# Three score banks, dummy matmuls in the router, a GpSimd drain, and the query and key biases split between ScalarE and GpSimd

**Profiler page.** One profiled execution on the slowest core, in us unless ns is written; L12 is line 12 of the kernel. 1 busy time (PEld: TensorE's weight loads), 2 busy tenths in 40 slices (PEclk: granted clock), 3 DMA queues, 4 the chain that ended last, 5 costly groups with the idle time before them and its releaser, 6 DMA issues. The chain is left out here.

```text
span 1118.0 us, 22011 instructions
## 1 busy us (share of the span) xinstructions
PE 803.5 (72%) x6146; PEld 542.9 (49%) x6147; DVE 778.4 (70%) x2011; ACT 559.7 (50%) x1471; POOL 509.8 (46%) x590
## 2 busy tenths in 40 slices
PE   1588888888862876630668888866339999999950
PEld 1223333332361654420335555546218999999940
DVE  7888878888159221165758888745886878888858
ACT  2046666666722433333277887852125656565532
POOL 5623344440022677753314535412145666666634
PEclk9569999999955899965789999965559999999985
DMA  7846656653052333361000000003922222222339
GB/s 238 181 94 130 138 117 133 125 121 68 3 188 59 94 102 99 102 194 38 7 15 15 21 14 14 1 1 114 411 93 67 92 91 87 91 89 89 86 121 301
DMA packets 107016, 113.06 MB, mean 101 GB/s; under 512 B 10704, under 2 KB 97632, under 8 KB 106208
## 3 DMA queue, kind: packets, MB, share of 16 engines
q1 hardware_dynamic: 91056, 76.46, 24.6%
q0 software_dynamic: 12288, 33.57, 9.8%
q10 hardware_dynamic: 3616, 2.36, 1.0%
HBM read 76.12 MB, written 36.24 MB: 100 GB/s over the span
## 5 line engine op out<-in xcount | busy, mean ns | idle before, releaser
L547 DVE TENSOR_REDUCE a_nm<-a_psA 128x2 f32<-128x512 f32 x256 | 167.8, 686 | 41.4 <-PE a_psA L645 39.2
L491 ACT ACTIVATE a_E<-a_psB 128x512 f32<-128x512 f32 x256 | 146.1, 597 | 91.6 <-PE a_psB L680 67.2
L1867 PE MATMUL L_t_psG<-L_t_xT,L_t_wtile 128*128 128x128 f32 x1280 | 160.2, 279 | 1.8 <-ACT L_t_xT L1659 1.5
L1867 PEld LDWEIGHTS L_t_psG<-L_t_xT,L_t_wtile 128*128 128x128 f32 x1280 | 154.7, 194 | 13.9 <-issue 10.0
L1630 POOL DMA_INDIRECT L_results<-L_t_y,L_target x128 | 127.6, 997 | 72.0 <-DVE L_t_y L1797 53.2
L1624 POOL DMA_INDIRECT L_t_x<-L_normed,L_source x128 | 124.6, 973 | 58.8 <-PE L_t_psX L1855 33.3
L680 PE MATMUL a_psB<-a_qstk,a_kstk 60*128 60x256 bf16 x512 | 97.1, 283 | 30.6 <-DMA a_kstk<-a_stack 11.9
L891 POOL TENSOR_TENSOR a_kexp<-a_kT,a_headmask 128x1024 f32<-128x1024 f32 x32 | 60.0, 1897 | 110.5 <-DVE a_kT L1037 84.1
L645 PE MATMUL a_psA<-a_kstk,a_qstk 60*128 60x256 bf16 x512 | 105.3, 301 | 5.9 <-DVE a_nm L547 3.3
L950 ACT ACTIVATE a_E<-a_S,a_nmax 128x128 f32<-128x128 f32 x256 | 98.7, 389 | 2.5 <-DVE a_rden L1066 2.5
L1686 ACT ACTIVATE L_t_wtile<-L_wup 128x1024 f32 x80 | 83.5, 1045 | 23.5 <-issue 14.1
(11 more groups left out here) (243 smaller groups left out, 1691.3 us busy)
## 6 DMA issues: line engine op xcount, KB each, us to landing
L_t_rows<-L_results SPq DMA_DIRECT2D x24, 512.0 KB, 4.7
a_stack<-a_hi SPq DMA_DIRECT2D x32, 192.0 KB, 2.4
a_qstk<-a_stack SPq DMA_DIRECT2D x32, 192.0 KB
a_kstk<-a_stack SPq DMA_DIRECT2D x32, 192.0 KB
a_stack<-a_mid SPq DMA_DIRECT2D x32, 128.0 KB, 2.2
L_normed<-L_r_xn SPq DMA_DIRECT2D x2, 2048.0 KB, 8.9
L_wdown<-in_L_down SPq DMA_DIRECT2D x1, 4096.0 KB, 34.9
L_wup<-in_L_up SPq DMA_DIRECT2D x1, 3072.0 KB, 17.8
```

Source lines behind the costliest of these rows:

```text
L491: nc.scalar.activation(E[:, c % 8], psB[c % 2][:], ACT.Exp, scale=SCALE0).then_inc(b_exp, 1)
L547: nc.vector.tensor_reduce(nm[:, v, tt, 4 * k + e:4 * k + e + 3:2], psA[c % 2][:], AX.X, ALU.max, negate=True).then_inc(a_max, 1)
L1867: last = nc.tensor.matmul(psG[b.u][:, f * P:f * P + P], wtile[:, b.u % 2, k, f * P:f * P + P], xT[:, b.u % 2, k, :], start=(k == 0), stop= ...
```

**Old kernel.**

| | before |
|---|---|
| time, median of 3 runs | 1119.79 us (1119.43 to 1120.23) |
| time of the profiled execution | 1119.77 us |
| its span | 1118.0 us |
| TensorE busy | 803.5 us, 72% |
| VectorE busy | 778.4 us, 70% |
| ScalarE busy | 559.7 us, 50% |
| GpSimd busy | 509.8 us, 46% |
| mean granted TensorE clock | 0.845 |
| last instruction of the first attention ends | 306.98 us |
| first router's logits are copied out | 331.40 us |

**Computes.**

```python
q = jnp.einsum('oc,bct->bot', Wq, target) + bq[None, :, None]
k = jnp.einsum('oc,bcs->bos', Wk, source) + bk[None, :, None]
v = jnp.einsum('oc,bcs->bos', Wv, source) + bv[None, :, None]
dot = jnp.einsum('bhdt,bhds->bhts', q, k) / math.sqrt(HEAD_DIM)
mask = target_mask[:, :, :, None] * source_mask[:, :, None, :]
dot = mask * dot - (1.0 - mask) * NEG
amap = jax.nn.softmax(dot, axis=-1) * mask
out = jnp.einsum('bhts,bhds->bhdt', amap, v)
...
logits = layernorm(x) @ router_w          # 16 experts, the best 2 (later 4) taken
x = x + jnp.tanh(g_ffn[0]) * experts(layernorm(x), logits)
```

**Change tried.**

`psA` has three banks in place of two, and chunk c of batch j uses bank (16 j + c) mod 3. The bank for it comes from `psND`, now a single one; the two transposes behind the evacuation write to `psQK` instead. The bias of queries and keys is added by ScalarE (`Identity` with a bias), and GpSimd multiplies by the mask before it splits. From the second step on, queries and keys are projected five batches ahead and no longer four. The loops of all engines in `attention0` are unrolled over the 16 batches. In each router TensorE runs 14 matmuls of 512 columns on constants ahead of the first transpose, and one more for each block. Behind the scatters of each expert stage stands one `drain` of GpSimd.

```diff
+SCORE_BANKS = 3
...
-def all_batches_first_apart(engine, body):
...
+def batch_by_batch(body):
+
+    for j in range(NB):
+        body(Batch(j // U, j % U))
...
-        psA = [m.psum(f"psA{i}", [P, 2, D]) for i in range(2)]
+        psA = [m.psum(f"psA{i}", [P, 2, D]) for i in range(SCORE_BANKS)]
...
-        psND = [m.psum(f"psND{i}", [P, 2, D]) for i in range(2)]
+        psND = m.psum("psND", [P, 2, D])
+        turned = psQK
...
+        def score_bank(b, c):
+
+            return psA[(16 * b.j + c) % SCORE_BANKS]
...
                 pool.wait_ge(qk_biased, b.after(1, 1))
+                if b.j == 0:
+                    pool.wait_ge(first_mask_spread, 16)
+                if b.j == U:
+                    pool.wait_ge(mask_spread, 16)
+                nc.gpsimd.tensor_tensor(qk[:, v, :].rearrange("p (w t) -> p w t", w=2),
+                                        qk[:, v, :].rearrange("p (w t) -> p w t", w=2),
+                                        mask_all[:, b.j:b.j + 1, :].broadcast_to([P, 2, D]), ALU.mult).then_inc(qk_masked, 1)
+                pool.wait_ge(qk_masked, b.after(1, 1))
...
+            def bias_qk(b):
+                v = b.u % 2
+                act.wait_ge(qk_proj, b.j + 1)
+                if b.j >= 2:
+                    act.wait_ge(parts_ready, b.j - 1)
+                for w, bias in ((0, bq), (1, bk)):
+                    last = nc.scalar.activation(qk[:, v, w * D:w * D + D], psQK[:, w, :], ACT.Identity, bias=bias[:, 0:1])
+                last.then_inc(qk_biased, 1)
...
+                    if c == 9 and b.j == 0:
+                        bias_qk(b.ahead(4))
+                    if c == 13 and not b.ahead(5).known_past(NB):
+                        bias_qk(b.ahead(5))
...
-            def bias_qk(b):
-                v = b.u % 2
-                dve.wait_ge(qk_proj, b.after(1, 1))
-                if not (isinstance(b.t, int) and b.j < 2):
-                    dve.wait_ge(parts_ready, b.after(1, -1))
-                for w, bias in ((0, bq), (1, bk)):
-                    last = nc.vector.scalar_tensor_tensor(qk[:, v, w * D:w * D + D], psQK[:, w, :], bias[:, 0:1],
-                                                          mask_all[:, b.j, :], ALU.add, ALU.mult)
-                last.then_inc(qk_biased, 1)
-
...
+                if x == 0 and 16 * b.j + c >= SCORE_BANKS:
+                    pe.wait_ge(a_max, 16 * b.j + c + 1 - SCORE_BANKS)
...
-                        pe.wait_ge(x_added, b.after(1, ADD_FREE - 1))
+                        if b.j > 0:
+                            pe.wait_ge(raw_ready, b.j)
...
+                pe.wait_ge(qk_biased, min(b.j + 6, NB))
+                if b.j > 0:
+                    pe.wait_ge(x_added, b.j)
                 for tt in range(2):
                     for r in range(2):
-                        last = nc.tensor.transpose(psND[v][:, tt, r * P:r * P + P], raw[:, v, r, tt * P:tt * P + P],
+                        last = nc.tensor.transpose(turned[:, tt, r * P:r * P + P], raw[:, v, r, tt * P:tt * P + P],
...
                 def third(i):
-                    if project and i == 1:
+                    if i == 1 and not n5.known_past(NB):
+                        project_qk(n5)
+                    if i == 2 and not n4.known_past(NB):
                         project_v(n4)
...
+        psW = m.psum("psW", [P, 4, P])
...
+            def stay_awake(times):
+                for _ in range(times):
+                    nc.tensor.matmul(psW[:], keep.ident_bf[:], keep.ones_bf[:].unsqueeze(1).broadcast_to([P, 4, P]),
+                                     start=True, stop=True)
+
+            stay_awake(14)
             transpose(0)
             for b in range(NB):
                 if b + 1 < NB:
                     transpose(b + 1)
                 pe.wait_ge(xT_ready, b + 1)
+                stay_awake(1)
...
+            nc.gpsimd.drain()
             joined.add_last(pool)
```

More of the change, by code:

```diff
@@ L270, in attention0 @@
             "raw_ready raw_T den_inv den_gated outT_ready out_back x_added")
-        mask_gated = m.sem("mask_gated")
+        mask_gated, qk_masked = m.sems("mask_gated qk_masked")
         block = ctx.enter_context(nc.Block())
-        AV_FREE, EXP_FREE, ADD_FREE, MAX_FREE = 16, 2, 2, 2
+        AV_FREE, EXP_FREE, MAX_FREE = 16, 2, 2
+        def score_bank(b, c):
+            return psA[(16 * b.j + c) % SCORE_BANKS]
         def first_turn(b):
@@ L364, in step @@
                     move_stacks(b.ahead(4))
-            all_batches(sp, step)
+            batch_by_batch(step)
             sp.wait_ge(keep.weights_loaded, 128)
@@ L434, in step @@
             def step(b):
-                n2, n4 = b.ahead(2), b.ahead(4)
-                if not n4.known_past(NB):
+                n2, n4, n5 = b.ahead(2), b.ahead(4), b.ahead(5)
+                if b.j == 0:
                     split_qk(n4)
@@ L439, in step @@
                     split_max(n2)
+                if not n5.known_past(NB):
+                    split_qk(n5)
                 if not n4.known_past(NB):
                     split_v(n4)
-            all_batches(pool, step)
+            batch_by_batch(step)
         @block.scalar
@@ L480, in evacuate_raw @@
                     act.wait_ge(raw_T, b.after(1, -1))
-                nc.scalar.activation(raw[:, v], psND[v][:], ACT.Copy).then_inc(raw_ready, 1)
+                nc.scalar.activation(raw[:, v], psND[:], ACT.Copy).then_inc(raw_ready, 1)
             def step(b):
                 more = not b.ahead(1).known_past(NB)
-                if not b.ahead(4).known_past(NB):
-                    load_context(b.ahead(4))
+                if not b.ahead(5).known_past(NB):
+                    load_context(b.ahead(5))
                 for c in range(H0):
@@ L495, in step @@
                         read_max(b.ahead(1))
-                    if c == 4 and not (isinstance(b.t, int) and b.j == 0):
+                    if c == 4 and b.j > 0:
                         evacuate_raw(before(b))
+                    if c == 9 and b.j == 0:
+                        bias_qk(b.ahead(4))
+                    if c == 13 and not b.ahead(5).known_past(NB):
+                        bias_qk(b.ahead(5))
+            act.wait_ge(weights_loaded, 96)
+            for u in range(U):
+                bias_qk(Batch(0, u))
+            load_context(Batch(1, 0))
             write_max(Batch(0, 0))
@@ L501, in _ @@
             read_max(Batch(0, 0))
-            all_batches_first_apart(act, step)
+            batch_by_batch(step)
             evacuate_raw(Batch(NB // U - 1, U - 1))
@@ L506, in _ @@
         def _(dve):
-            dve.sem_inc(x_added, ADD_FREE)
             def split_mask():
@@ L546, in maxima @@
                     tt, e, k = chunk(c)
-                    nc.vector.tensor_reduce(nm[:, v, tt, 4 * k + e:4 * k + e + 3:2], psA[c % 2][:], AX.X, ALU.max,
+                    nc.vector.tensor_reduce(nm[:, v, tt, 4 * k + e:4 * k + e + 3:2], score_bank(b, c)[:], AX.X, ALU.max,
                                             negate=True).then_inc(a_max, 1)
             def normalise(b):
-                v = b.u % 2
-                ps = psND[v][:].rearrange("p a (h w) -> p a h w", w=2 * HD0)
+                ps = turned[:].rearrange("p a (h w) -> p a h w", w=2 * HD0)
                 dve.wait_ge(raw_T, b.after(1, 1))
@@ L567, in add @@
                 xj = keep.x[:, b.j, :]
-                nc.vector.tensor_tensor(xj, psND[b.u % 2][:, 0, :], xj, ALU.add).then_inc(x_added, 1)
+                nc.vector.tensor_tensor(xj, turned[:, 0, :], xj, ALU.add).then_inc(x_added, 1)
             def bias_first(u):
@@ L572, in bias_first @@
                     dve.wait_ge(weights_loaded, 96)
-                    dve.wait_ge(first_mask_spread, 16)
-                bias_qk(Batch(0, u))
                 bias_v(Batch(0, u))
@@ L591, in step @@
                     maxima(n2, (8, 9))
-                if not n4.known_past(NB):
-                    bias_qk(n4)
                 if not n2.known_past(NB):
                     maxima(n2, (10,))
-                if not (isinstance(b.t, int) and b.j == 0):
+                if b.j > 0:
                     add(before(b))
                 if not n2.known_past(NB):
-                    maxima(n2, (11, 12, 13))
+                    maxima(n2, (11, 12, 13, 14))
                 if not n4.known_past(NB):
@@ L602, in step @@
                 if not n2.known_past(NB):
-                    maxima(n2, (14, 15))
+                    maxima(n2, (15,))
                 if not n3.known_past(NB):
@@ L608, in _ @@
             dve.wait_ge(mask_gated, 1)
-            all_batches_first_apart(dve, step)
+            batch_by_batch(step)
             add(Batch(NB // U - 1, U - 1))
-            dve.wait_ge(x_added, NB + ADD_FREE)
+            dve.wait_ge(x_added, NB)
         @block.tensor
@@ L623, in project_qk @@
             def project_qk(b):
-                if not (first_turn(b) and b.u == 0):
-                    pe.wait_ge(qk_biased, b.after(1, 0))
```

(33 more changed lines are left out.)

**Predicted.** It saw no engine full in the first attention's loop, VectorE fullest, and TensorE busy at half clock in the routers. 1119.8 us less 19 (first attention) and 10 (routers) gave 1091 us, range 1073 to 1107.

**Outcome.** Faster: a run takes 1.2% less time than it did.

| | before | after |
|---|---|---|
| median | 1119.92 us (4 executions, 1119.43 to 1120.23) | 1105.32 us (4 executions, 1102.96 to 1111.43) |
| span of the profiled execution | 1118.0 us | 1103.9 us |
| last addition of the first attention begins | 306.56 us | 306.24 us |
| first router's logits copied out | 331.40 us | 328.17 us |
| second attention's first statistic | 515.88 us | 506.23 us |

The ratio is 0.9883, with a 95% interval of 0.9865 to 0.9901: 1.2% faster, 13.1 us by the ratio and 14.6 us by the medians. Forecast were 29 us, a time of 1091 us with a range of 1073 to 1107 us. The executions of the changed kernel also lie farther apart, 8.5 us between lowest and highest, against 0.8 us before; 14 later executions of the kernel before spread over 4.1 us.

A forecast was written before the change was run, and what follows sets the result against it.

The forecast's parts named there:

- The drain, "worth nothing much": Behind the scatters of each expert stage: the added GpSimd drain was given no gain in the sum.
- The loop, 1.35 us less a batch: First attention's batch loop: a batch falls from 14.95 to 13.6 us, 19 us over 14 batches.
- the bias leaving VectorE: First attention's loop: adding the query and key bias elsewhere frees VectorE of 0.84 us a batch.
- the transfer waits: First attention's loop: projecting a batch earlier should take away most of 6.3 us of waits in 100 us.
- The start, "about 1 us, which unrolling gives back": Start of the first attention: longer GpSimd work costs about 1 us, and unrolling the loops gives that back.
- the gain per batch times 14: First attention: 1.35 us less a batch, counted over 14 batches, makes 19 us.
- The routers, 5 us each: Both routers: dummies hold 2.4 GHz, a block falls from 1.13 to 0.82 us, 10 us in both.
- The side against it: Clock stays at 1.2 GHz, dummies cost 14 us, ScalarE keeps the first attention's batch at 14.95 us: 1134 us; slower 0.09.

**Why the prediction was wrong.**

The forecast was 1091 us: 19 us from the first attention, 10 us from the routers, nothing from the drain. Measured were 1105.3 us. Three parts made the gain that came, each measured by itself against the kernel before: a GpSimd drain alone 6.1 us (1114.0 us against 1119.5), the dummy matmuls of the routers alone 2.9 us (1116.3 us), and the whole change to the first attention alone 5.5 us (1115.0 us), all by the ratios. The largest of them, the drain, took most of a standstill of the whole core away from the border between the first expert stage and the second attention (8.6 us of VectorE's time before, 1.8 us after). The main cause of what was missing is the first attention, with 5.5 us in place of 19; in the two profiled executions of the kernel before and the whole change its end moved by 0.3 us only. There it won 5.9 us over ten batches of the loop and 2.8 us over the next four, and gave 2.0 us back ahead of them and 6.2 us in the last batch.

- **The drain, "worth nothing much".** This step failed outright. The kernel before has a row for it: 9.65 us of GpSimd's idle time, put down to its own queue, with all engines idle for 8.6 us of them. It had not been looked at. With the drain GpSimd stands ahead of its additions, where it waits for rows anyway.
- **The loop, 1.35 us less a batch.** Right in sign, mis-sized: 0.59 us (15.42 to 14.83 us between two evacuations of a batch's weighted values by ScalarE, mean of ten). The sum credited the bias leaving VectorE and the transfer waits as if each wait were a cost. With two banks in place of three, and all else changed, a batch took 15.39 us. By seven batches in which the clock was 1.00 in each trace, it is 15.34 us with the old first attention, 15.27 us with all but the third bank, and 14.80 us with it: the third bank gave nearly all, and everything else together next to nothing in the loop. With the bias back on VectorE a batch took 14.70 us, no longer than with it on ScalarE (14.72 us in the nine batches at clock 1.00). The waits had gone over from the maxima to the exponentials: in 100 us TensorE's loads and matmuls of the transposed scores waited 33.4 and 4.6 us for maxima before and not at all after, and 1.4 and 4.2 us for exponentials before, 23.4 and 7.1 us after.
- **The start, "about 1 us, which unrolling gives back".** Mis-sized. In the first three batches GpSimd sets the pace, with hardly a gap between one split and the next: 6.1 us a batch before and 7.1 us after. Its multiplication took 1.27 us, and the bias that VectorE did together with the mask in 0.95 us now takes ScalarE 0.94 us beside it. The first maximum came at 45.5 us in place of 41.5, the first evacuation 2.0 us later. With the bias back on VectorE the first maximum was back at 41.5 us, and the first evacuation came at 82.96 us, 2.6 us earlier than in the kernel before. The Trainium skill, "GPSIMD Engine Reference", in its first paragraphs, says that GpSimd is the wrong engine for ordinary elementwise arithmetic, with VectorE about twice as fast. The trace agrees in direction: 1.27 us for the mask alone against 0.95 us for bias and mask on VectorE.
- **The last batch.** The forecast took the gain per batch times 14 and looked at no end. The kernel before did the last batch in 8.6 us between evacuations, at granted clock 1.00. The changed one took 14.8 us, because the clock fell to 0.50 at about 290 us, behind a stretch in which TensorE's work had gaps of up to 1.0 us. With 64 more matmuls in the last two batches, which nobody reads, the clock stayed at 1.00 and the batch took 9.6 us; with two score banks in place of three it stayed at 1.00 too, and the batch took 9.6 us. So 5.2 of the 6.2 us are the clock, and 1.0 us is the rest of the change.
- **The routers, 5 us each.** The clock did rise, and a block took 0.83 us, against 0.82 forecast. The miss is the 14 matmuls ahead of the first transpose, which the sum put at nothing: they start only when the router's weights have landed, run mostly at 1.2 GHz, take 5.43 us, and hold the first transpose up by 2.6 us. Left are 2.9 and 2.1 us in the trace of the whole change. The Trainium skill, "TensorE: Matmul & The Clock Gate", section "What's actually happening", says that 1.2 GHz is the state at rest and that activity releases the full clock. This trace agrees: mean clock 0.55 from 309 to 314 us, under the 14 matmuls, and 1.00 from 314 to 329 us, where it was 0.50 before. The busy time alone does not tell the clock: the router of the kernel before was busy 10.00 of 10.00 us at clock 0.50, and so was the last batch of the changed kernel, 6.00 of 6.00 us.
- **The side against it**, by which the clock stays low in the routers and ScalarE, with two more operations a batch, stops the loop's gain, came in its second half only. The waits put the loop's pace on ScalarE and TensorE, which hand two banks of scores to each other, but at 14.83 us and not at the old pace. That is read from the waits: ScalarE's two operations are not it, as the pace stayed without them, and no run gave these scores a third bank.

The rest of the 14.1 us between the two traces is 1.6 us in the second expert stage and 0.7 us in the second attention. With the change to the first attention alone these stretches were 239.5 and 244.2 us, as with the whole; with the bias and the mask back on VectorE they were 241.1 and 245.9 us, as long as before or longer. Why is open. So is why the clock fell in the last batch in three traces with three banks and in none with two; only that the clock made the batch slow is shown.

**What to carry to other kernels.**

Sum idle time at the borders of stages as carefully as busy time in the loops: a wait of an engine on its own queue, with all others idle, was worth as much here as the whole change to the first attention (6.1 and 5.5 us). A wait that disappears only pays as far as the next pair of engines that wait for each other lets it; ask which two engines hand buffers to each other, and how many buffers lie between them. An operation that leaves one engine lands on another: the multiplication by the mask made GpSimd, which set the pace at the start, 1 us a batch slower there. And dummy matmuls have to end before the real work is ready, and TensorE's clock has to be looked at where a loop runs out, since a faster loop can lose there what it won.

**What the runs showed of the hardware.**

The same program, with 64 more matmuls in its last two batches, finished the last one 5.2 us sooner, since the clock stayed at 1.00. With an explicit drain behind its indirect transfers GpSimd stood idle for 8.6 us there, and the border behind it cost 2.8 us in place of 9.65. TensorE stayed at clock 0.50 while it was busy 10.00 of 10.00 us with transposes and matmuls of 16 columns, and at 1.00 in the same blocks with 14 matmuls of 512 columns ahead of them and one in each. The clock fell at a different place in one execution of nearly the same program (0.73 from 170 to 175 us), and in three of ten loop batches of the kernel before (0.90 to 0.92); the changed kernel's executions spread over 8.5 us.
